# Softmax heads: ScalarE's program written out for all heads, and the maxima stored ahead of the key and value loads

**Profile.** The page is one execution under the profiler, slowest core; times in us unless marked ns, Lnnn a source line. Parts: engine busy times, 40 slices in busy tenths (PEclk is TensorE's granted clock), DMA queues, the critical chain, the costliest instruction groups (busy, mean ns, idle before and its releaser), DMA issues. The chain is left out here.

```text
span 7285.0 us, 235159 instructions
## 1 busy us (share of the span) xinstructions
PE 6277.0 (86%) x87979; PEld 4258.7 (58%) x87979; DVE 4851.3 (67%) x8094; ACT 3258.3 (45%) x5652; POOL 2365.2 (32%) x2687
## 2 busy tenths in 40 slices
PE   6799999999995686799999960897799999999977
PEld 4366666666664553587787860565455555555546
DVE  5798889888963301454554553113789999999976
ACT  2177777777781142233333310122444444444432
POOL 0011111121111000000000013002299999999951
PEclk7699999999997787899999955998999999999976
DMA  3211111111115314101100041324811111111133
GB/s 116 84 40 42 40 40 41 40 41 45 44 30 136 99 41 134 51 1 30 30 1 21 1 135 37 76 71 125 244 48 37 37 37 37 38 38 37 36 78 95
DMA packets 424935, 428.71 MB, mean 59 GB/s; under 512 B 77729, under 2 KB 397961, under 8 KB 419051
## 3 DMA queue, kind: packets, MB, share of 16 engines
q1 hardware_dynamic: 342123, 339.77, 16.8%
q0 software_dynamic: 62528, 59.16, 3.5%
q10 hardware_dynamic: 19712, 21.53, 0.9%
HBM read 253.62 MB, written 166.55 MB: 58 GB/s over the span
## 5 line engine op out<-in xcount | busy, mean ns | idle before, releaser
L653 DVE TENSOR_REDUCE softmax_part_max<-softmax_ring 128x1 f32<-128x512 f32 (+1 forms) x2880 | 1624.3, 630 | 223.1 <-PE softmax_ring L560 165.4
L2577 POOL TENSOR_TENSOR retention_decayed<-retention_third,retention_decay_table 128x384 f32<-128x384 f32 x1728 | 1690.4, 1006 | 107.9 <-ACT retention_third L2599 103.9
L2558 DVE TENSOR_TENSOR retention_decayed<-retention_scores,retention_decay_table 128x768 f32<-128x768 f32 x1728 | 1655.2, 958 | 90.6 <-PE retention_scores L2519 59.4
L689 ACT ACTIVATE softmax_probs<-softmax_scores 128x768 f32<-128x768 f32 x1728 | 1392.3, 811 | 380.2 <-PE softmax_scores L584 266.9
L2599 ACT COPY retention_third<-retention_scores 128x384 f32<-128x384 f32 x1728 | 826.5, 478 | 893.2 <-PE retention_scores L2519 893.2
L2519 PE MATMUL retention_scores<-retention_q_half,retention_k_piece 96*32 96x384 bf16 x20736 | 1183.4, 326 | 37.2 <-DMA retention_v_piece<-ret_v 29.7
L2531 PE MATMUL retention_sums<-retention_decayed,retention_v_piece 128*32 128x288 f32 x13824 | 1181.3, 407 | 3.1 <-POOL retention_decayed L2577 0.6
L560 PE MATMUL softmax_ring<-softmax_k_next,softmax_q_next 96*32 96x512 bf16 (+1 forms) x11520 | 1114.6, 371 | 45.7 <-DMA softmax_k_next<-rope_k 31.6
L584 PE MATMUL softmax_scores<-softmax_q_third,softmax_k_piece 99*32 99x384 bf16 x13824 | 891.3, 329 | 61.3 <-DMA softmax_q_third<-maxima 28.6
L2519 PEld LDWEIGHTS retention_scores<-retention_q_half,retention_k_piece 96*32 96x32 bf16 x20736 | 623.2, 95 | 523.4 <-DVE retention_decayed L2558 43.3
L595 PE MATMUL softmax_sums<-softmax_probs,softmax_v_piece 128*32 128x192 f32 x13824 | 886.7, 328 | 11.7 <-ACT softmax_result L670 6.0
(11 more groups left out here) (318 smaller groups left out, 7929.9 us busy)
## 6 DMA issues: line engine op xcount, KB each, us to landing
ret_v<-ret_proj_values SPq DMA_DIRECT2D x8, 1728.0 KB, 8.5
retention_v_piece<-ret_v SPq DMA_DIRECT2D x144, 96.0 KB
softmax_q_third<-rope_q SPq DMA_DIRECT2D x192, 54.0 KB
softmax_q_next<-rope_q POOLq DMA_DIRECT2D x64, 162.0 KB, 4.1
softmax_k_piece<-rope_k SPq DMA_DIRECT2D x192, 54.0 KB
softmax_k_next<-rope_k POOLq DMA_DIRECT2D x64, 162.0 KB, 6.9
ret_q<-ret_proj_parts SPq DMA_DIRECT2D x48, 216.0 KB, 2.9
ret_k<-ret_proj_parts SPq DMA_DIRECT2D x48, 216.0 KB, 3.1
```

The costliest lines, as they stand in the source:

```text
L653: nc.vector.reduce_max(part_max[:, j, c:c + 1], ring[m % DEEP][:, 0:CHUNKS[c][1]], axis=X)\
L689: nc.scalar.activation(probs[n % 4][:, :].rearrange("p (c q) -> p c q", c=2), scores[n % 2][:, :, 0:QC], ACT.Exp, scale=scale).then_inc(ex ...
L2558: nc.vector.tensor_tensor(weights[n % 4][:, 0:2 * QC].rearrange("p (c q) -> p c q", c=2), scores[n % 2][:, 0:2, 0:QC], table[:, table_at(n ...
L2577: nc.gpsimd.tensor_tensor(weights[n % 4][:, 2 * QC:HALF], third[n % 3][:, :], table[:, at:at + QC], ALU.mult)\
```

**Timings so far.**

| | us |
|---|---|
| median of 3 runs | 7266.24 (7263.55 to 7268.18) |
| the profiled execution, its own time | 7286.52 |
| its span | 7285.0 |
| TensorE matmuls busy in the span | 6277.0 (86%) |
| VectorE busy | 4851.3 (67%) |
| ScalarE busy | 3258.3 (45%) |
| exponentials (L689), 1728 of 811 ns | 1392.3 |

**Computes.**

```python
scale = hd ** (-0.5)
attn = jnp.einsum('bhnd,bhmd->bhnm', q * scale, k)
attn = jax.nn.softmax(attn, axis=-1)
out = jnp.einsum('bhnm,bhmd->bhnd', attn, v)
```

**Modification.** ScalarE's loop is gone: all 32 heads are written out, and the head's number is a constant. The last third's sums are copied in the second step of the next head for every head but the last. In SyncE's loop the store of the next head's maxima stands ahead of the first load of keys and values, where it stood behind it.

```diff
@@ SyncE
                     load_q(h + 1, i)
+                maxes_to_rows(h + 1)
                 for i in range(PIECES - 1):
 
                     sp.wait_ge(valued, h * STEPS + 2 * TILES + (i + 1) * PT)
                     load_kv(h + 1, i)
                     if i == 0:
-                        maxes_to_rows(h + 1)
                         for third in range(2):
                             load_maxes(h + 1, third)
@@ ScalarE
-            def exponentials(h, first, last, last_head=False):
+            def exponentials(h):
+                last_head = h == n_heads - 1
                 for n in range(STEPS):
...
                     if t == 1 and third:
                         copy_sums(h, third - 1)
-                    elif t == 1 and not first:
+                    elif t == 1 and h:
                         copy_sums(h - 1, 2)
-                if last:
-                    copy_sums(h, 2)
 
             copy_top(0)
-            with act.Fori(0, n_heads // GROUP - 1) as group:
-                for i in range(GROUP):
-                    exponentials(group * GROUP + i, i == 0, i == GROUP - 1)
-            for i in range(GROUP):
-                exponentials(n_heads - GROUP + i, i == 0, i == GROUP - 1, i == GROUP - 1)
+            for h in range(n_heads):
+                exponentials(h)
+            copy_sums(n_heads - 1, 2)
```

More of the change, by code:

```diff
@@ L389, in softmax_heads @@
     STEPS = 3 * TILES
-    GROUP = 4
     PIECES = 3
```

**Forecast.** TensorE was taken to set the pace in the softmax stage, losing time at edges between heads. Gains of 34 and 28.6 us, summed to 63, less 5 for surfacing waits, gave 7208 us; range 7190 to 7245 us.

**After the run.** New time over old: 0.9923, so faster.

The changed kernel takes 7213.36 us (median of 4 runs, 7202.11 to 7216.92) beside 7267.21 us for the kernel before in the same comparison: 54 us less by the medians, a ratio of 0.9923 with a 95% interval of 0.9911 to 0.9936.

The account below looks back on a forecast made before the run.

Parts of the forecast that it names:

- Six edges at 5.6 us, 34 us in all: Edges of ScalarE's loop: 140 matmuls missing at one, 5.6 us; six edges cost about 34 us, clock included.
- One edge coincides with a jump in TensorE's own loop, which stays: At one of ScalarE's six loop edges TensorE's loop also jumps; a few microseconds there may not come back.
- Moving the copy is worth 0.3 us at an edge at most: Copy of the last third's sums, moved to the next head in ScalarE's program: worth at most 0.3 us an edge.
- The store ahead of the loads takes most of 28.6 us of waits: Every head: maxima stored first can be loaded some 6 us sooner, removing most of TensorE's 28.6 us of waits.
- 5 us off for waits that surface behind these: Softmax stage: 5 us taken off the summed gain of 63 us for waits surfacing behind those removed.
- The strongest rival, a stall for the long straight program in every head: ScalarE's written-out program stalls once per head: 31 edges at 5.6 us, giving 7377 us; slower was given 0.03.

**Why the prediction was right, and where one step of it was not.**

The main cause of the gain is at six edges of ScalarE's loop. There the copy of the last sums stood ahead of the jump back, waited for the last values, and so held the jump until they had come; the jump's 3.5 us, and then a table load of 1.28 us, followed, while TensorE was idle for 5.1 us; its granted clock was 0.50 in the 4 us after that. The heads behind such an edge took 63.1 us, and 55.9 us with the loop gone (five of the six, without the one that TensorE's own jump lengthens too). ScalarE's part of the change alone made the kernel 36 us faster (ratio 0.9950, 0.9936 to 0.9964). The second cause is the store of the maxima: moved alone, it gave 25 us (0.9965, 0.9951 to 0.9978). Together the two ratios make 0.9915, and the whole change measured 0.9923 (0.9911 to 0.9936): the parts add up within their intervals.

**Six edges at 5.6 us, 34 us in all: right.** The 5.6 us were read from the matmuls missing in two 4 us stretches, which ran 4 and 56 where steady work runs 100 each. ScalarE's part alone gave 36 us. Doubling the number of groups, and so adding eight edges, cost 57 us, 7 us each; the six heads behind an edge fell from 63.2 to 56.8 us, 6.4 each, while the others moved by 0.2. So 5.6 was somewhat low: the two stretches leave out the idle time that had begun ahead of them (44 matmuls in the 4 us before) and the rest of the slow clock behind them (84 matmuls at 0.86 in the 4 us after).

**One edge coincides with a jump in TensorE's own loop, which stays: right.** With ScalarE's loop gone that head fell only from 63.3 to 61.1 us, and the other five from 63.1 to 55.9.

**Moving the copy is worth 0.3 us at an edge at most: wrong, and this is the step that failed.** It priced the copy by its own 0.32 us and not by what stands behind it in ScalarE's program. With the loop and its six jumps kept and only the copy moved to the next head (the first head taken out of the loop, which also took the table load out), the kernel was 34 us faster, about as much as without the loop. With that loop and the copy put back ahead of the jump, the gain was all but gone (ratio 0.9994, 0.9983 to 1.0006), though no table load stood in the loop; with the loop written out and the copy at the end of every fourth head, the gain was there again, 33 us. By the head times, from one trace of each kernel, and against the 55.9 us of a head without a loop, a jump alone adds 0.9 us, a copy that waits at the end of a head adds nothing that shows, a jump behind a waiting copy adds 5.7 us, and 7.2 us with the table load. So moving the copy is worth 4.8 us at an edge where the jump stays, not 0.3. In the trace the branch starts at 830.9 us, with the copy, in the kernel before; with the copy moved it starts with the last exponential, and its time passes while the next head's exponential waits for the same last values. The time came out as forecast all the same, because the change did both, and either alone brought nearly the whole gain.

**The store ahead of the loads takes most of 28.6 us of waits: right.** Moved alone it gave 25 us, and no wait for the maxima is listed any more. At one head's end, the same in both traces, the loads of the maxima went out 4.5 us after the terms were ready, where it was 10.7 us before: sooner by the 6 us that were forecast, and by more than the longest wait of 2.0 us.

**5 us off for waits that surface behind these: the sum came out, the 5 us themselves are not shown.** 58 us were forecast, and the medians differ by 54 us, but the interval of the ratio runs from 46 to 65 us, too wide to tell. No single wait took the place of those removed. In the two profiled executions the softmax stage differs by 66 us, but that of the kernel before took 7286.52 us, 20 us more than its median, so the medians count.

**The strongest rival, a stall for the long straight program in every head: it did not happen.** ScalarE, with all 32 heads written out, has no wait for "issue" in the stage.

On the jump, the Trainium skill ("Advanced Engine Details and Errata", section "Control Flow Timing") gives a compare-and-branch about 108 ns. By that, as an estimate, the six jumps would cost under a microsecond; the trace differs, with 40 to 50 ns for the record of the branch and 2.5 to 3.9 us until the next instruction, and the measurement decides. On the table load the Trainium skill ("ScalarE: Activation LUTs", section "What ACT_TABLE_LOAD costs") gives about 1283 ns for the load itself, and the trace agrees, with 1283 ns for the seven on the line of the exponential, one in each turn of the loop.

**What to carry to other kernels.**

On ScalarE here, an instruction that waited ahead of a jump held the jump back, so that the wait and the jump added up; with it behind the first work of the next turn, the jump passed while the engine would have waited anyway, and the edge was 4.8 us cheaper. Look for such pairs at the end of a loop. Price a moved instruction by what it holds back in its engine's program, not by its own duration. The same goes for a transfer with a long way (store, then load back): issue its first half as soon as its data are there, ahead of loads that have time.

**What was not expected of the hardware.**

The time from a branch back to the next instruction on ScalarE's queue was 3.1 to 3.9 us at the six edges of the kernel before, and 2.5 to 2.8 us at the six with the copy moved; how far back it jumped made no visible difference (3.4 us of "issue" for a group of two heads, 3.5 for four). What the time is spent on stays open: no experiment varied it.

TensorE's granted clock was 0.50, the lower of its two levels (1.2 of 2.4 GHz), in the 4 us after the 5.1 us of idle time at such an edge, and 0.86 in the next 4 us. These two stretches ran 56 and 84 matmuls where steady work runs 200 in all; the 60 missing are 2.4 us at 25 a microsecond, an estimate of what the clock adds. With the 4.7 us of ScalarE's own delay, jump and table load, that is about the 7.2 us by which such a head was longer than without ScalarE's loop.

TensorE's own loop has edges of the same kind, which the change leaves: the heads behind its two jumps took some 59 us each in the changed kernel, and the others 55.2 on average.
